# Value products of two groups at a time in the first attention, and a reordered second front and causal attention

### Which function is being tuned?

```python
x = L0_attn_x                                    # (2, 1024, 512)
xn = _layernorm(x)
x = x + attention(xn, qkvw, qkvb, ow, ob) + _L0_ffn_ref(xn, ...)
xn = _layernorm(x)
x = x + causal_attention(xn, Wq, bq, Wk, bk, Wv, bv, Wo, bo) + _L1_ffn_ref(xn, ...)
# attention, per head (hd = 16):
scores = einsum('bhqd,bhkd->bhqk', q, k) / sqrt(hd)
ctx = einsum('bhqk,bhkd->bhqd', softmax(scores), v)
# _L1_ffn_ref:
mask = norm(xn) > 64.0
y = where(mask, xn @ w8.T, xn @ w4.T) + bias     # w4, w8: dequantised tables
```

### What does the change do?

In the first attention the value products of two groups are issued back to back, at every second group (`values_at`), so that four score pairs and eight transposed tiles lie between them; the exponentials have four buffers there, the fourth in `wo[:, 1]`, where the high part of the 8-bit weights was kept. The split of those weights moves to the end of the first attention on GpSimd, behind that of the value weights. The residual and the row load of the second front's chunks 0 and 1 move ahead of the last stores of the first attention, and VectorE's last reciprocals move into chunk 0 of the front. The layer norm of the next chunk is spread over the last q and k tiles and the value tiles. In the causal attention the diagonal groups of each half of the queries come first, and the masks of the second half are made ahead of a context store. `prs` and `P_RING` get an index for the layer throughout.

```diff
@@ -96,7 +96,7 @@
             at = lambda m: (first + m, m * P, m * P)
-            tiles += [[at(0)], [at(1), (first + 3, 3 * P, 0)], [at(2)]]
+            tiles = [[at(0)], [at(1), (first + 3, 3 * P, 0)], [at(2)]] + tiles
         for n, pieces in enumerate(tiles):
@@ -148,8 +148,15 @@
 PV_BANK = 3
-P_RING = 3
+P_RING = (4, 3)
 PV_LAG = 2
+
+
+def values_at(l, n):
+
+    if l:
+        return [n - PV_LAG] if n >= PV_LAG else []
+    return [n - PV_LAG - 1, n - PV_LAG] if n % 2 and n > PV_LAG else []
 
@@ -337,7 +344,7 @@
         prx = sb("prx", [P, QUAD, CHUNK])
-        prs = [pr[:, 0], pr[:, 1], prx[:, :, :]]
+        prs = [[pr[:, 0], pr[:, 1], prx[:, :, :], wo[:, 1]][:P_RING[l]] for l in range(2)]
 
@@ -730,9 +737,10 @@
                         reciprocal_loads(pool, l, i + 1)
-                    residual(l, i)
-                    if i + 1 < CHUNKS:
-                        row_loads(pool, l, i + 1)
+                    if i or l == 0:
+                        residual(l, i)
+                        if i + 1 < CHUNKS:
+                            row_loads(pool, l, i + 1)
                     if l == 0 and i == 0:
@@ -795,11 +803,11 @@
                         denominators(it - 1, 0)
+                    masks(it, diagonals[1])
                     context_store(it, 0)
...
                         pool.wait_ge(D["wt_used"], START + 2 * KT)
-                        for n, (hi, w, lo) in enumerate(((w4_hi, w4, w4_lo), (w8_hi, w8, w8_lo))):
-                            split(n, hi[:, :, :], w[:, :, :], lo[:, :, :])
+                        split(0, w4_hi[:, :, :], w4[:, :, :], w4_lo[:, :, :])
                     if it == last - 1 and l == 0:
@@ -816,7 +824,6 @@
                         row_loads(pool, l + 1, 1)
-                    masks(it, diagonals[1])
                     if it:
@@ -828,6 +835,7 @@
                 context_store(last - 1, 1)
+                masks(last, diagonals[1])
                 if l == 0:
@@ -835,13 +843,19 @@
                 reciprocal_store(last - 1, 1)
-                reciprocal_store(last, 0)
                 if l == 0:
...
                     reciprocal_loads(pool, 1, 1)
-                masks(last, diagonals[1])
+                    residual(1, 0)
+                    row_loads(pool, 1, 1)
+                reciprocal_store(last, 0)
                 context_store(last, 1)
                 if l == 0:
+                    pool.wait_ge(S["pv_done"], START + nb * STEPS)
+                    cols = slice(2 * DIM, 3 * DIM)
+                    split(1 + QKT, wv_hi[:, :, :], wqkv[:, :, cols], wqkv_lo[:, :, cols])
+                    split(2 + QKT, w8_hi[:, :, :], w8[:, :, :], w8_lo[:, :, :])
+                    pool.memset(vt[:, :, :, HD:], 1.0).then_inc(s_ones, 1)
                     pool.wait_ge(S["cx_out1"], 5 * DMA * STEPS)
@@ -859,10 +873,6 @@
 
-            pool.wait_ge(A[0]["pv_done"], START + len(GROUPS[0]) * STEPS)
-            cols = slice(2 * DIM, 3 * DIM)
-            split(2 + QKT, wv_hi[:, :, :], wqkv[:, :, cols], wqkv_lo[:, :, cols])
-            pool.memset(vt[:, :, :, HD:], 1.0).then_inc(s_ones, 1)
             front(1)
@@ -957,7 +967,7 @@
                                 act.activation(nrm[:, 1], nrm[:, 0], ACT.Sqrt).then_inc(S["nsqrt"], 1)
-                        if more and ot == LN_SQRT:
+                        if more and ot == (QKT - 1 if l else LN_SQRT):
                             deviation(l, i + 1)
@@ -1095,8 +1116,10 @@
                     dve.wait_ge(S["x_in0"], DMA * i)
-                for t in range(TT):
+                for t in tiles:
                     dve.bn_stats(stats[:, t], xb[0][:, t]).then_inc(S["stat"], 1)
+                if not rest:
+                    return
                 dve.wait_ge(S["stat"], START + (TT + 1) * i + TT)
@@ -1218,11 +1241,8 @@
                                               ALU.mult).then_inc(S["hw"], 1)
-                    else:
-                        if i:
-                            turned_rest(i)
-                        if more:
-                            context(l, i + 1)
+                    elif i:
+                        turned_rest(i)
                     for ot in range(QKT):
@@ -1235,11 +1255,17 @@
                         if more:
+                            if l and ot == 0:
+                                context(l, i + 1)
                             if l and ot == PROJECT:
                                 mix(l, i + 1)
-                            if ot == LN_STATS:
+                                if i == 0:
+                                    reciprocals(0, STEPS - 1, 1)
+                            if l and ot >= QKT - TT:
+                                statistics(l, i + 1, then, [ot - QKT + TT], False)
+                            if l == 0 and ot == LN_STATS:
                                 statistics(l, i + 1, then)
-                            if ot == LN_SQRT:
+                            if l == 0 and ot == LN_SQRT:
                                 normalise(l, i + 1, then)
@@ -1256,6 +1282,10 @@
                         slot(QKT + t)
+                        if l and more and t == 0:
+                            statistics(l, i + 1, then, ())
+                        if l and more and t == 2:
+                            normalise(l, i + 1, then)
                         if l == 0 and i == 0:
@@ -1356,22 +1376,21 @@
                     if t == 0:
-                        reciprocals(STEPS - 2, 0)
+                        reciprocals(l, STEPS - 2, 0)
                     if t == 1:
-                        reciprocals(STEPS - 2, 1)
+                        reciprocals(l, STEPS - 2, 1)
                         if l:
-                            reciprocals(STEPS - 1, 0)
+                            reciprocals(l, STEPS - 1, 0)
                     if l and t == 2:
...
                     turned_rest(0)
-                    for qh in range(QHS):
-                        reciprocals(STEPS - 1, qh)
+                    reciprocals(l, STEPS - 1, 0)
                 else:
...
                     mix(2, 2, 2, tiles=[0])
-                    reciprocals(STEPS - 1, 1)
+                    reciprocals(l, STEPS - 1, 1)
                     mix(2, 2, 2, tiles=[1, 2])
@@ -1667,6 +1686,8 @@
                             lo, hi = (6, 7) if t % 2 == 0 else (2, 3)
+                            if i == 0 and t == 0:
+                                pe.wait_ge(s_split, 2 * (3 + QKT))
                             parts_product(banks[lo], parts(w4_hi, w4_lo), split_tok(t), True, {}, between)
@@ -1755,13 +1776,14 @@
                         pe.wait_ge(S[f"vload{it % NSTAGE}"], START + DMA * (it // NSTAGE + 1))
-                    if pieces[0][0] == 0:
+                    opens = g == 0 or groups[g - 1][0] != qh
+                    if opens:
                         pe.wait_ge(S["cx"], START + 2 * it + qh)
...
                                             vst[l][it % NSTAGE][:, kt, VW * j:VW * (j + 1)],
-                                            prs[n % P_RING][:, j, at:at + CHUNK - off], start=kt == 0, stop=last)
+                                            prs[l][n % P_RING[l]][:, j, at:at + CHUNK - off], start=opens, stop=last)
                     ins.then_inc(S["pv_done"], 1)
@@ -1780,8 +1802,8 @@
                             score_masks(m + half)
-                        if half == 0 and n >= PV_LAG:
-                            weigh_values(n - PV_LAG)
+                        for v in values_at(l, n) if half == 0 else ():
+                            weigh_values(v)
                     it, g = divmod(n, nb)
...
```

More of the change, by code:

```diff
@@ L705, in split_qk @@
                 cols = slice(ot * P, (ot + 1) * P)
-                split(2 + ot, wqk_hi[ot][:, :, :], wqkv[:, :, cols], wqkv_lo[:, :, cols])
+                split(1 + ot, wqk_hi[ot][:, :, :], wqkv[:, :, cols], wqkv_lo[:, :, cols])
             def residual(l, i):
@@ L762, in masks @@
                         pool.wait_ge(S["e_done"], START + 4 * (nb * it + g + 1))
-                        block = prs[(nb * it + g) % P_RING][:, :, off:off + m * P]
+                        block = prs[l][(nb * it + g) % P_RING[l]][:, :, off:off + m * P]
                         if m > 1:
@@ L985, in exponential @@
                     act.wait_ge(S["s_ready"], START + 4 * n + k + 1)
-                    if k == 0 and n >= P_RING:
-                        act.wait_ge(S["pv_done"], START + n - P_RING + 1)
-                    o = prs[n % P_RING][:, SIDES * j + side, off:]
+                    if k == 0 and n >= P_RING[l]:
+                        act.wait_ge(S["pv_done"], START + n - P_RING[l] + 1)
+                    o = prs[l][n % P_RING[l]][:, SIDES * j + side, off:]
                     act.activation(o, banks[ring_use(l, score_place(l, 4 * n + k))[0]][:, off:], ACT.Exp, scale=SCALE)\
@@ L1087, in sparsemax, with reciprocals, statistics @@
                 return w
-            def statistics(l, i, then):
+            def reciprocals(l, it, qh):
+                S = A[l]
```

(18 more changed lines are left out.)

### Where does the old version spend its time?

The page is one execution under the profiler, slowest core; times in us unless marked ns, Lnnn a source line. Parts: engine busy times, 40 slices in busy tenths (PEclk is TensorE's granted clock), DMA queues, the critical chain, the costliest instruction groups (busy, mean ns, idle before and its releaser), DMA issues.

```text
span 2016.5 us, 28053 instructions
## 1 busy us (share of the span) xinstructions
PE 1917.4 (95%) x10800; PEld 913.7 (45%) x10800; DVE 1329.5 (66%) x1726; ACT 978.1 (49%) x1913; POOL 468.2 (23%) x707
## 2 busy tenths in 40 slices
PE   6999999999999999999999969999999999999999
PEld 4453434333333333333333337667555555555533
DVE  3675554658999999999996213433547888888822
ACT  1100101106888878888888611111205777777751
POOL 2021111013111211212214240210013344445440
PEclk9989999997999999999999879999997999999999
DMA  5646573452443334433432043524255554567434
GB/s 212 169 133 176 151 194 95 126 122 39 73 71 49 53 50 62 76 56 72 93 50 73 9 117 127 172 102 144 96 119 80 92 86 83 98 111 126 94 118 148
DMA packets 152269, 207.59 MB, mean 103 GB/s; under 512 B 25960, under 2 KB 96584, under 8 KB 150088
## 3 DMA queue, kind: packets, MB, share of 16 engines
q1 hardware_dynamic: 121048, 145.19, 32.4%
q0 software_dynamic: 29600, 60.33, 12.0%
q10 hardware_dynamic: 1488, 0.29, 0.1%
HBM read 131.25 MB, written 73.40 MB: 101 GB/s over the span
## 4 chain that ended last, share of the span: by engine, by line
PE 82%; DVE 7%; DMA 5%; issue 3%; ACT 2%; POOL 1%; ACTq 0%; DVEq 0%; POOLq 0%
PE pair L1695 18%; PE bank L1762 18%; PE pair L1393 15%; PE bank L1741 9%; PE pair L1405 8%; PE bank L1393 6%; DVE mx L1301 5%; PE bank L1405 2%; PE pair L1411 2%; DMA q_parts<-arena 1%; PE pair L1559 1%; PE bank L1420 1%; DMA bqk<-in_bqk 1%; DMA bd4s<-in_bd 1%; DMA res<-arena 1%
## 5 line engine op out<-in xcount | busy, mean ns | idle before, releaser
L1301 DVE TENSOR_REDUCE mx<-pair 128x2 f32<-128x1024 f32 (+2 forms) x840 | 894.5, 1104 | 138.2 <-PE pair L1695 70.5
L989 ACT ACTIVATE arena<-bank 128x512 f32<-128x512 f32 (+1 forms) x1084 | 564.0, 589 | 212.5 <-PE bank L1741 207.6
L989 ACT ACTIVATE prx<-bank 128x512 f32<-128x512 f32 (+1 forms) x539 | 285.7, 588 | 89.6 <-PE bank L1741 88.6
L774 POOL DMA_DIRECT2D ctx<-cx x256 | 125.6, 497 | 551.5 <-ACT cx L879 550.1
L1741 PE MATMUL bank<-qst_first,kst_first 50*128 50x512 f32 (+2 forms) x628 | 233.9, 453 | 3.8 <-ACT prx L989 3.5
L947 ACT ACTIVATE arena<-pair,bqk 128x512 fp32r<-128x512 f32 x64 | 44.1, 689 | 338.7 <-PE pair L1393 174.6
L1762 PE MATMUL bank<-arena 128*32 128x512 f32 (+3 forms) x1632 | 202.2, 576 | 1.3 <-ACT cx L879 1.3
L1741 PE MATMUL bank<-qst_third,kst_third 50*128 50x512 f32 (+3 forms) x560 | 200.4, 437 | 3.0 <-ACT arena L989 2.2
L1741 PE MATMUL bank<-qst_second,kst_second 50*128 50x512 f32 (+3 forms) x560 | 201.7, 436 | 0.3
L1695 PE MATMUL pair<-kst_second,qst_second 48*128 48x512 f32 (+3 forms) x560 | 191.0, 447 | 7.5 <-DVE mx L1301 7.5
L1695 PE MATMUL pair<-kst_third,qst_third 48*128 48x512 f32 (+3 forms) x560 | 179.0, 424 | 5.9 <-DVE mx L1301 5.9
(11 more groups left out here) (189 smaller groups left out, 2327.1 us busy)
## 6 DMA issues: line engine op xcount, KB each, us to landing
q_parts<-arena SPq DMA_DIRECT2D x32, 512.0 KB, 3.1
k_parts<-arena SPq DMA_DIRECT2D x32, 512.0 KB, 3.0
v_ones<-arena SPq DMA_DIRECT2D x32, 512.0 KB, 3.3
arena<-v_ones SPq DMA_DIRECT2D x22, 512.0 KB, 9.3
qst_first<-q_parts SPq DMA_DIRECT2D x72, 128.0 KB, 4.3
kst_first<-k_parts SPq DMA_DIRECT2D x72, 128.0 KB, 7.4
wo<-code_halves POOLq DMA_DIRECT2D x8, 1024.0 KB, 6.3
prx<-code_halves POOLq DMA_DIRECT2D x8, 1024.0 KB, 5.8
```

Source lines behind the costliest of these rows:

```text
L774: pool.dma_start(ctxd[l][it * QUAD * HD + j * HD:it * QUAD * HD + (j + 1) * HD, cols], cx[32 * j:32 * j + HD, qh]).then_inc(S[f"cx_out{qh} ...
L989: act.activation(o, banks[ring_use(l, score_place(l, 4 * n + k))[0]][:, off:], ACT.Exp, scale=SCALE)\
L1301: ins = dve.reduce_max(mx[:, it % 2, half, 2 * side:2 * side + 2, qt:qt + 1], pair[n % 2][:, :, at:at + w], AX)
```

### How fast was the old version?

| | before |
|---|---|
| median of 3 runs | 2022.15 us (2020.03 to 2032.97) |
| profiled execution, its time | 2018.22 us |
| its span | 2016.5 us |
| PE busy | 1917.4 us (95%) |
| DVE busy | 1329.5 us (66%) |
| ACT busy | 978.1 us (49%) |
| POOL busy | 468.2 us (23%) |
| PE, DVE, ACT busy in 600 to 1100 us (first attention) | 498.20, 449.23, 402.18 of 500 us |
| PE busy in 1160 to 1200 us (start of the second front) | 20.55 of 40 us |

### What happened to the run time?

Slower: a run takes 7.5% more time than it did.

| | before | after |
|---|---|---|
| median of 3 runs | 2022.15 us | 2172.93 us (2171.1 to 2177.21) |
| ratio to before | | 1.0751, 95% interval 1.0679 to 1.0824 |
| span of the profiled execution | 2016.5 us | 2169.3 us |
| first maxima of the first attention to first q product of the second front | 444.9 to 1157.8: 712.9 us | 445.1 to 1334.5: 889.4 us |
| first to last q and k product of the second front | 291.3 us | 280.4 us |

The account below looks back on a forecast made before the run. TensorE looks full, but the first attention was taken as bound by a loop through the other engines. 2022 + 55 - 18 - 6 = 2053, about 2052 us, 8 times in 10 between 2000 and 2080.

Parts of the forecast that it names:

- The loop: First attention: four pairs filled between value blocks with two pair buffers make two groups take 5.74 us, not 5.24; adds 55 to 60 us.
- The value block: First attention: two value blocks back to back should take about 1.85 us, estimated from 1.00 us for one.
- The second front: Start of the second front and its layer norm: 18 us gained from two waits, 6 us from spreading the layer norm.
- two waits at its start: Second front: TensorE's waits of 12.6 us for VectorE and 6.8 us for a projection sum, moved away for 18 us.
- the layer norm: Second front: spreading the layer norm was taken to gain 6 us.
- The late reciprocal: Start of the second front: a reciprocal with late data held VectorE, so TensorE waited 12.6 us; to be moved away.
- The causal order: Causal attention: reordering worth a few us either way, since masks hardly held anything; counted as zero.
- The other side: First attention: reductions keep pace, each couple saves 0.3 to 0.45 us; about 1950 us; faster by over 1% given 0.18.

### Why was the prediction wrong?

The main cause of the result is the order that pairing the value products of two groups forces on TensorE in the first attention, and it costs twice: about 54 us because TensorE waits for pair buffers, and about 117 us because the chip then grants it half the clock in two of three value blocks. With the value products alone issued group by group again, the rest of the change kept, the program took 2005.3 us in place of 2172.9 us, and the first attention 718.5 us in place of 889.4 us: 170.9 us for the pairing. With the pairing kept and the waits filled by repeated, harmless matmuls, the granted clock rose from 0.83 to between 0.98 and 1.00, and the first attention took 772.7 us: 54.2 us for the order, 116.7 us for the clock.

1. The loop. The prediction said that four score pairs between value blocks, with two pair buffers, make two groups take 5.74 us where they took 5.24 us, and that this adds 55 us. That step held. The paired kernel does this where the clock stays full (value blocks that start at 798.96 and 804.65 us, 5.69 us apart); with the waits filled value blocks start 5.69 us apart as well; the cost measured with the clock held was 54.2 us.

2. The value block. The prediction took 1.85 us for two blocks in a row. At full clock it is 1.85 us exactly, but in the paired kernel (the kernel after), in 500 to 1100 us, 59 of 88 value blocks, each behind a stretch of scores with waits, ran wholly or mostly at 1.2 GHz and took 2.9 to 3.6 us. This is the step that failed: the sum priced TensorE's new waits as time lost and left their effect on the clock at zero. There two groups took 6.78 us on the mean (600 us over 354 / 4). The 117 us of the clock, counted as nothing, are nearly the whole distance from the forecast of 2052 us to 2173 us.

3. What makes the clock fall. Filling the waits with work brought it back, so these thin stretches are part of the cause. The amount of waiting alone is not: with no pairing and VectorE made so slow that TensorE was idle for 15% and for 27% of the time, the clock stayed at 1.00 and 0.99, and all but 3 of 372 value blocks at full clock; there no more than 3.0 us pass between two value blocks. Nor is the double block needed: with its halves parted by half a group the clock still fell, with one exception only around the stretches of scores that at full clock last 3.6 to 3.7 us from the end of one value block to the next, which come twice a step; behind 15 of 25 of them the next value block took 1.3 to 1.9 us in place of 1.00, and behind 10 it did not. In the paired kernel a stretch of 3.83 us or more of scores with waits lies ahead of every block, and two of three blocks ran slow; with the waits filled the stretches are as long, and 2 of 104 blocks did. So in these kernels the clock fell often only where a long stretch without value products had waits in it. The stretches are alike ahead of slow and fast blocks (3.84 us ahead of one of 1.85 us and ahead of one of 3.51 us), so what picks the slow ones is open, and so is whether the waits as such or the denser matmuls that filled them weigh more. The Trainium skill, "TensorE: Matmul & The Clock Gate", section "A second HAM failure mode: psum-queue depth-cycling", says that frequent short idle spells between groups of matmuls can make the clock swing between its two levels. The paired kernel agrees, with 0.83 granted; the kernel with most idle time, evenly spread, kept 0.99, so short idle spells alone were not enough here.

4. The second front. The prediction took 18 us for two waits at its start and 6 us for the layer norm, 24 us in all. With everything in the change but the pairing the program gained 17.8 us (2023.1 to 2005.3; 0.9895, interval 0.9863 to 0.9928). The two waits were 25.3 us before and 17.3 us in that kernel, so they gave 8 us and not 18 us. These are the waits in the kernel without the pairing:

```profile
PE bank L1410 <- DVE arena L1070: 9.2, 1, 9.2
PE pair L1422 <- DVE arena L1250: 8.1, 2, 5.0
```

and this is its chain where the front begins:

```profile
1163.43 1.92 POOL wv_hi L704
1165.43 6.47 POOL wqkv_lo L706
1171.90 1.85 POOL w_hi L704
1173.81 4.50 POOL w_lo L706
1178.31 0.91 POOL arena L856
1179.23 3.03 DMA q_parts<-arena
1182.35 0.70 ACT arena L955
```

The late reciprocal is no longer in this chain, but the stores of q wait for the ones that GpSimd writes into the value tile (L856), and that write now stands behind two splits. It ends at 1179.22 us, where it ended at 1182.80 us in the chain of the kernel before: the wait that was moved away had another one close behind it.

```profile
1181.85 0.95 POOL arena L865
```

5. The causal order was counted as zero. The part of the program behind the last q and k product took 567.4 us before, 563.6 us in the kernel with all but the pairing, and 554.4 us in the kernel after. In all seven traces with the new order it is 554.4 to 563.6 us, but no run put the causal order back alone, so how much of this is due to it is not shown.

6. The other side, that reductions keep pace and pairing saves 0.3 to 0.45 us per two groups, did not happen: TensorE's waits for the score maxima rose from 18.7 to 98.6 us.

### What carries over to other kernels?

Price a new wait of TensorE twice: as idle time, and as the clock of the work behind it. Grouping dense matmuls leaves long sparse stretches between them; if these contain waits, read the granted clock of the dense block itself and not only of the whole stage. And a buffer added on one side (here a fourth for the exponentials) bought nothing while the ring that paces the loop (two pair buffers) stayed as it was: without the pairing two groups took 5.42 us with it and 5.41 us before.

### What did the runs show of the hardware that was not expected?

Adding work made the kernel faster: 480 repeated matmuls in places where TensorE waited took the program from 2173 to 2061 us, 240 of them to 2103 us. With VectorE slowed, twenty-seven percent of idle time, evenly spread, left the clock at 0.99, while the paired kernel, whose TensorE was idle for 11% in gaps of at most 0.41 us each, got 0.83. The fall is sharp: in one place of the paired kernel the scores ran at 1.00 (800.80 to 804.60 us) and the value block right behind them at 0.51.
